# Octonion feed-forward on one core: Down's leftover chunk in three matmuls for four

## The edit

In Down's leftover chunk the low halves' 85 rows are split. Their first 43 rows (`BOTH`) are copied by DMA under the 85 high rows of the same form, with the same rows of the weights copied under the weights: one matmul has 128 rows. The other 42 rows (`TAIL`) of one form (the guest) are copied under the 85 low rows of the form it is paired with (the host), in the weights likewise. A pair of forms that add into the same output then takes three matmuls where it took four: the guest's high rows with its own 43 low ones, the host's high rows (85 only) and the host's low rows with the guest's 42. As written, part 0 is the host's high rows, part 1 the host's low rows with the guest's, part 2 the guest's 128 rows. 21 copies for each group of 256 rows are issued on the queue that loads and stores, and 13 once for the weights. The level moves ahead of the form in the layout of h's operand. The leftover chunk of Down's weights is made first of its three, Down takes this chunk last (except in the last group), and the order of the units and the lists of the other engines are written anew. The power for a later group's variance, one sum of the autocorrelation's fold and some small tiles move too.

```diff
+    BOTH = P - REST
+    TAIL = REST - BOTH
+    HOST = {0: 6, 6: 3, 3: 4, 4: 2, 2: 7, 7: 0, 1: 5, 5: 1, **{f: f + 4 for f in range(8, 12)}, 12: 11, 13: 10, 14: 9, 15: 8}
...
-    STEADY = ("+U10' G01 +U11' G00 U01 +G01 L00 +G00 U00 +U01 L01 +L00 L10 +U00 L11 +L01 N0 +L10 G11 X0 +L11 +N0 +G11 H0 H1 "
+    STEADY = ("+U10' G01 +U11' G00 L00 U01 +G01 +G00 U00 +L00 +U01 L01 L10 +U00 L11 +L01 N0 +L10 G11 X0 +L11 +N0 +G11 H0 H1 "
               "F' G10 *F' X1 N1 +G10 U10 U11 +N1")
...
-        hop = sb("hop", [P, 8, 2 * NJ, 2, P], F16)
+        hop = sb("hop", [P, 8, 2, 2 * NJ, P], F16)
...
+            for rows in (slice(0, BOTH - 1), slice(BOTH - 1, BOTH)):
+                sp.dma_start(wd[REST + rows.start:REST + rows.stop, 0:NSD:2, 2, :], wd[rows, 0:NSD:2, 2, :]).then_inc(w_stacked, 16)
+            for host, guest in GUESTS:
+                sp.dma_start(wd[REST:REST + TAIL, host, 2, :], wd[BOTH:REST, guest, 2, :]).then_inc(w_stacked, 16)
...
+            def stack(g, Y):
+
+                sp.wait_ge(h_ready, h_no[g, 2, Y] + 1)
+                a, b = halves[g, 2]
+                for first, signal in ((NJ + 4 * Y, spec_stacked[g % 2]), (4 * Y, term_stacked[g % 2])):
+                    for rows in (slice(0, BOTH - 1), slice(BOTH - 1, BOTH)):
+                        sp.dma_start(hop[REST + rows.start:REST + rows.stop, a:b + 1:b - a, 0, first:first + 4, :],
+                                     hop[rows, a:b + 1:b - a, 1, first:first + 4, :]).then_inc(signal, 16)
+                    together = 4 if first == NJ else 1
+                    for guest in range(first, first + 4, together):
+                        sp.dma_start(hop[REST:REST + TAIL, a:b + 1:b - a, 1, HOST[guest]:HOST[guest] + together, :],
+                                     hop[BOTH:REST, a:b + 1:b - a, 1, guest:guest + together, :]).then_inc(signal, 16)
...
+            for g in range(2, G - 1):
+                stack(g - 1, sooner(g - 1)[1])
+                store(g - 1, 0)
+                if g + 2 < G:
+                    load_x(g + 2)
+                stack(g, sooner(g)[0])
+                store(g - 1, 1)
...
+                    if c == 2:
+                        if which == 0:
+                            pe.wait_ge(w_stacked, 16 * (6 + len(GUESTS)))
+                            pe.wait_ge(spec_stacked[g % 2], 16 * 9 * (g // 2 + 1))
+                        else:
+                            pe.wait_ge(term_stacked[g % 2], 16 * 12 * (g // 2 + 1))
+                        for part in range(3):
+                            for kind, Y, s, slot, form, guest_slot, guest in pairs:
+                                if kind != which or s // 2 not in banks or s not in spots:
+                                    continue
+                                at = T * (s % 2) + P * Y
+                                dst = last_quarter[:, at:at + P] if spots == (0,) else acc[:, bank[n], s // 2, at:at + P]
+                                half = halves[g, c][t]
+                                if part == 0:
+                                    lhs, rhs = hop[0:REST, half, 0, form, :], wd[0:REST, slot, c, :]
+                                elif part == 1:
+                                    rows = slice(0, REST + TAIL)
+                                    lhs, rhs = hop[rows, half, 1, form, :], wd[rows, slot, c, :]
+                                    if kind == 1 and Y == 1 and slot in TWICE:
+                                        rhs = wtwice[rows, TWICE.index(slot), :]
+                                else:
+                                    lhs, rhs = hop[:, half, 0, guest, :], wd[:, guest_slot, c, :]
+                                last = nc.tensor.matmul(dst, lhs, rhs, start=which == 0 and c == order[0] and s // 2 not in seen,
+                                                        stop=part == 2 and c == order[-1] and Y == 1 and s % 2 == 1,
+                                                        skip_group_check=which == 1)
+                                seen.add(s // 2)
+                        continue
```

More of the change, by code:

```diff
@@ L55, in octonion_ffn_attention_kernel, with stepped @@
     NS, NSD = 24, 26
+    BOTH = P - REST
+    TAIL = REST - BOTH
+    HOST = {0: 6, 6: 3, 3: 4, 4: 2, 2: 7, 7: 0, 1: 5, 5: 1, **{f: f + 4 for f in range(8, 12)}, 12: 11, 13: 10, 14: 9, 15: 8}
+    pairs = []
+    for which, table in enumerate((DOWN_SPECTRAL, DOWN_TERMS)):
+        for Y in range(2):
+            for s in range(4):
+                two = [(slot, form) for q, slot, form in table[Y] if q == s]
+                (guest_slot, guest), (slot, form) = two if HOST[two[0][1]] == two[1][1] else two[::-1]
+                pairs.append((which, Y, s, slot, form, guest_slot, guest))
+    def stepped(first, step, count=2):
+        return slice(first, first + step * (count - 1) + 1, step)
+    GUESTS = ((stepped(11, 4), stepped(0, 4)), (stepped(9, 4), stepped(2, 4)), (stepped(3, 4), stepped(8, 4)), (stepped(1, 4), stepped(10, 4)),
+              (stepped(17, 2), stepped(16, 6)), (stepped(21, 2), stepped(18, 2)), (stepped(25, 1, 1), stepped(18, 1, 1)))
+    TWICE = (19, 21, 23)
     DIRECTS = 2
@@ L149, in octonion_ffn_attention_kernel @@
             spare += [(halves[u[1], c][u[2]], u) for c in range(NC) if (u[1], c) in halves]
-    power_at = {h_no[0, 1, 0]: 2}
-    power_before = {max(h_no[g - 2, 2, 0], h_no[g - 2, 2, 1]) + 1: g for g in range(3, G)}
+    power_at = {h_no[0, 1, 0]: 2, **{max(h_no[g - 2, 2, 0], h_no[g - 2, 2, 1]): g for g in range(3, G)}}
     dot_at = {h_no[g - 1, 2, 0]: g for g in range(2, G)}
@@ L193, in octonion_ffn_attention_kernel @@
         vr = sb("vr", [P, NTILE], F32)
[L194 to L197, removed]
+        twos = sb("twos", [P, 4 * NT], F32)
+        r0, hv, rr, mh = [twos[:, NT * i:NT * i + NT] for i in range(4)]
+        one_half = few[:, 23:24]
         rs = sb("rs", [P, NTILE], F32)
@@ L240, in octonion_ffn_attention_kernel @@
         w_in = [sem(f"w_in{m}") for m in range(3)]; gate_rest = sem("gate_rest"); spread_done = sem("spread_done"); tab_in = sem("tab_in"); out_st = sem("out_st")
+        w_stacked = sem("w_stacked"); spec_stacked = [sem(f"spec_stacked{i}") for i in range(2)]; term_stacked = [sem(f"term_stacked{i}") for i in range(2)]
         const_done = sem("const_done"); padded = sem("padded"); pchain = sem("pchain"); zeroed = sem("zeroed"); row_zero = sem("row_zero"); table_in = sem("table_in")
@@ L269, in operand @@
                 return xop[rows, G % 2, form, level, P * t:P * (t + 1)]
-            return hop[rows, halves[g, c][t], form, level, :]
+            return hop[rows, halves[g, c][t], level, form, :]
         def dot_room(g, t):
@@ L282, in half_of @@
             a, b = halves[g, c]
-            return hop[0:WIDE[c], a:b + 1:b - a, first:first + 4, level, :]
+            return hop[0:WIDE[c], a:b + 1:b - a, level, first:first + 4, :]
         def by_tile(a):
@@ L344, in _ @@
+            for rows in (slice(0, THIRDS), slice(THIRDS, REST)):
+                sp.dma_start(wtwice[rows, :, :], wd[rows, TWICE[0]:TWICE[-1] + 1:2, 2, :]).then_inc(w_stacked, 16)
+            for at, guest in ((slice(0, 3, 2), slice(20, 23, 2)), (slice(1, 2), slice(24, 25))):
+                sp.dma_start(wtwice[REST:REST + TAIL, at, :], wd[BOTH:REST, guest, 2, :]).then_inc(w_stacked, 16)
             sp.wait_ge(slots_done, len(slots_no))
-            sp.wait_ge(eights_done, eights_no["T", 2, 2] + 1)
+            sp.wait_ge(eights_done, eights_no["T", 2, 1] + 1)
@@ new lines, in store @@
+            def store(g, t):
+                k = NT * g + t
+                left = D
+                if k == NTILE - 1:
+                    for i, left in enumerate((D // 2, T)):
+                        sp.wait_ge(part_out, i + 1)
+                        sp.dma_start(out_rows[k, :, left:D >> i], zx[:, t, left:D >> i]).then_inc(out_st, 16)
+                sp.wait_ge(out_done, k + 1)
+                sp.dma_start(out_rows[k, :, 0:left], zx[:, t, 0:left]).then_inc(out_st, 16)
+                if g < G - 1:
+                    sp.wait_ge(out_st, 16 * (k + 1))
+                    sp.dma_start(zx[:, t, :], x_rows[k + NT, :, :]).then_inc(zx_in[t], 16)
@@ new lines, in sooner @@
+            def sooner(g):
+                return (0, 1) if h_no[g, 2, 0] < h_no[g, 2, 1] else (1, 0)
+            for Y in sooner(0):
+                stack(0, Y)
+            load_x(3)
+            store(0, 0)
+            stack(1, sooner(1)[0])
+            store(0, 1)
+            for g in range(2, G - 1):
[5 more added lines that the diff above has]
+                store(g - 1, 1)
@@ L365, in _ @@
+            stack(G - 2, sooner(G - 2)[1])
+            store(G - 2, 0)
+            for Y in sooner(G - 1):
+                stack(G - 1, Y)
+            store(G - 2, 1)
+            for t in range(NT):
+                store(G - 1, t)
             sp.wait_ge(out_st, 16 * NTILE + 32)
@@ L526, in weights @@
                     take_banks(u)
[L527 to L532, removed]
```

(149 more changed lines are left out.)

277 lines of the change are left out of this document (95 added, 182 removed), and 4 rows, old and new, of the table opening.

## The program it belongs to

```python
def oct_ternary_linear(xp, W):          # W (8, out, in), ternary after dequantisation
    M = jnp.einsum('jik,jod->koid', S_OCT, ternary_dequant(W))   # S_OCT: octonion product
    return jnp.einsum('...id,koid->...ko', xp, M)
# x (1, 2048, 1024); w_gate, w_up (8, 341, 128); w_down (8, 128, 341)
xn = layernorm(x)
h = silu(oct_ternary_linear(xn, w_gate)) * oct_ternary_linear(xn, w_up)   # 8 x 341
ffn = oct_ternary_linear(h, w_down)
out = x + autocorrelation_aggregate(xn) + ffn
```

## The kernel as it stood

| what | value |
|---|---|
| time, median of 3 | 570.73 us (568.41 to 570.88) |
| profiled execution, its own time | 570.29 us |
| its span | 568.3 us |
| TensorE busy (matmul / weight load) | 555.0 (98%) / 523.9 us (92%) |
| VectorE / ScalarE / GpSimd busy | 471.2 (83%) / 384.4 (68%) / 466.6 us (82%) |
| matmuls | 6,852, of them Down's 3,072 |
| chain that ended last | TensorE 73%, GpSimd 13%, issue 8% |

### Profiler output for the unedited kernel

The page is one execution under the profiler, slowest core; times in us unless marked ns, Lnnn a source line. Parts: engine busy times, 40 slices in busy tenths (PEclk is TensorE's granted clock), DMA queues, the critical chain, the costliest instruction groups (busy, mean ns, idle before and its releaser), DMA issues.

```text
span 568.3 us, 16773 instructions
## 1 busy us (share of the span) xinstructions
PE 555.0 (98%) x6852; PEld 523.9 (92%) x6852; DVE 471.2 (83%) x1227; ACT 384.4 (68%) x622; POOL 466.6 (82%) x337
## 2 busy tenths in 40 slices
PE   7999999999989999999999999999999999999998
PEld 6899988899979999999999999999999999999997
DVE  4977998795968879888889879988989879975965
ACT  5789889866875578845985578755985484645430
POOL 3517559998997989998989988998989987999950
PEclk9999999999999999999999999999999999999999
DMA  9720201001320030200320040101310011102022
GB/s 208 181 76 2 75 10 68 1 1 40 112 76 1 3 135 16 76 2 38 114 75 2 2 149 25 53 3 40 111 75 2 3 75 40 38 2 76 2 76 77
DMA packets 11880, 30.70 MB, mean 54 GB/s; under 512 B 1994, under 2 KB 5658, under 8 KB 11802
## 3 DMA queue, kind: packets, MB, share of 16 engines
q1 hardware_dynamic: 11802, 29.62, 16.2%
HBM read 21.23 MB, written 8.39 MB: 52 GB/s over the span
## 4 chain that ended last, share of the span: by engine, by line
PE 73%; POOL 13%; issue 8%; DVE 2%; DMA 2%; ACT 1%; SPq 0%; POOLq 0%; ACTq 0%; DVEq 0%
PE acc L568 26%; PE acc L432 15%; PE acc L425 14%; PE acc L442 10%; POOL hop L1889 4%; PE acc L481 4%; POOL hs L1882 2%; POOL hs L1877 2%; POOL hs L1881 2%; PE acc L455 2%; DMA hop<-in_w_gate 2%; PE acc L498 2%; POOL hs L1876 1%; POOL hop L1886 1%; PE acc L511 1%
## 5 line engine op out<-in xcount | busy, mean ns | idle before, releaser
L568 PE MATMUL acc<-wd,hop 128*128 128x128 f16 (+1 forms) x2944 | 169.9, 219 | 0.0
L568 PEld LDWEIGHTS acc<-wd,hop 128*128 128x128 f16 (+1 forms) x2944 | 166.8, 98 | 0.4
L856 ACT ACTIVATE pk<-acc 128x512 f32<-128x512 f32 (+1 forms) x120 | 66.6, 556 | 78.7 <-PE acc L442 29.8
L1886 POOL TENSOR_TENSOR hop<-hx,hop 128x1024 f16<-128x1024 f32 (+1 forms) x46 | 98.2, 2135 | 7.3 <-ACT hop L924 7.3
L1889 POOL TENSOR_TENSOR hop<-hs,hop 128x1024 f16<-128x1024 f32 (+1 forms) x46 | 98.2, 2134 | 6.8 <-ACT hop L934 6.3
L1876 POOL TENSOR_TENSOR hs<-hx 128x512 f32<-128x512 f32 (+1 forms) x47 | 60.3, 1282 | 35.6 <-DVE hx L1441 23.8
L442 PE MATMUL acc<-wl,xop 128*128 128x172 f16 x1024 | 83.4, 237 | 1.8 <-DVE hx L1447 1.6
L1330 DVE TENSOR_TENSOR bd<-acc,pk 128x256 f32<-128x256 f32 (+1 forms) x104 | 40.9, 393 | 48.9 <-ACT pk L856 48.8
L442 PEld LDWEIGHTS acc<-wl,xop 128*128 128x128 f16 x1024 | 77.8, 97 | 3.5 <-DVE hx L1447 2.1
L1881 POOL TENSOR_TENSOR hs<-hs 128x512 f32<-128x512 f32 (+1 forms) x47 | 59.8, 1273 | 3.7
L1882 POOL TENSOR_TENSOR hs<-hs 128x512 f32<-128x512 f32 (+1 forms) x47 | 60.4, 1285 | 0.0
(11 more groups left out here) (202 smaller groups left out, 1070.7 us busy)
## 6 DMA issues: line engine op xcount, KB each, us to landing
xr<-in_x SPq DMA_DIRECT2D x16, 512.0 KB, 4.3
zx<-in_x SPq DMA_DIRECT2D x16, 512.0 KB, 3.6
out_y<-zx SPq DMA_DIRECT2D x15, 512.0 KB, 2.6
hop<-in_w_gate SPq DMA_DIRECT2D x2, 480.0 KB, 9.5
hop<-in_w_up SPq DMA_DIRECT2D x1, 960.0 KB
hop<-in_w_down SPq DMA_DIRECT2D x1, 960.0 KB, 17.3
hop<-in_w_down SPq DMA_DIRECT2D x1, 404.0 KB, 16.8
hop<-in_w_gate SPq DMA_DIRECT2D x2, 192.0 KB, 7.4
```

What stands on the lines that cost most here:

```text
L568: last = nc.tensor.matmul(dst, operand(g, c, t, form, level), wd[0:WIDE[c], slot, c, :], start=which == 0 and c == CHUNKS[0] and s // 2 no ...
L856: nc.scalar.activation(pk[:, q % 2, :, 0:wide], pair[:, :, T:T + wide], ACT.Copy, scale=XS if u[0] == "X" else 1.0).then_inc(copied, 1)
L1886: nc.gpsimd.tensor_tensor(half_of(g, c, 4 * Y, 1), by_tile(h), half_of(g, c, 4 * Y, 0), ALU.subtract).then_inc(h_free, 1)
```

## On the chip

| | before | after |
|---|---|---|
| time, median | 569.76 us (568.41 to 570.88, 4 runs) | 554.54 us (553.78 to 557.16, 4 runs) |
| span of the profiled execution | 568.3 us | 552.0 us |
| TensorE busy | 555.0 us, 6,852 matmuls | 539.7 us, 6,596 matmuls |

The time before is now the median of four executions and not of three.

The account below looks back on a forecast made before the run. TensorE was taken to bound the kernel, with no slack: 570.7 us less 15.7 for 256 matmuls at 61.3 ns gives 555.0, plus 3 charged for copies, GpSimd and the first and last groups: 558.0 us, range 554.5 to 565.5.

Parts of the forecast that it names:

- The main cause: TensorE sets the time, busy all 70.00 us of two steady stretches; one in four of Down's leftover-chunk matmuls goes, 256 fewer.
- the 3 us given back for copies, GpSimd and the last group: Charge of 3 us for keeping GpSimd's chain fed, a later first Down and the last group's wait for copies: 558.
- the start of 570.7 us: Time of the kernel before that the forecast subtracted from: 570.7 - 15.7 = 555.0 us.
- A fuller matmul is free: Down's leftover chunk: the 85-row form costs 61.3 ns, the 128-row form 61.0 ns, so filling empty rows is free on TensorE.
- The price of a matmul: Down's leftover chunk: 62.8 us busy over 1,024 matmuls is 61.3 ns each, so 256 fewer save 15.7 us.
- All of it stands on the path, since the engine has no slack: TensorE: the whole 15.7 us saved shortens the run, 570.7 to 555.0 us, before the 3 us charged.
- 2.4 us once: One of TensorE's few waits over the whole run, listed beside 3.5 us for a constant at the start and small items.
- The fear that the first Down would come late behind the copies of weights: Start of Down: its first unit comes after a longer queue of weight copies; part of the 3 us charged.
- The other side, 575 us through late copies: h's copies land late behind stores, or TensorE idles for GpSimd: some 2.5 us at 8 groups, 20 against 15.7; slower 0.07.

## Looking back

### Why the prediction was right, and where its sum was wrong

The change replaced four matmuls over the leftover chunk of 85 rows by three, with DMA copies that fill the empty rows, and wrote the order of the units anew. The forecast was 558.0 us (554.5 to 565.5), and 554.54 us was measured, 15.2 us less than the 569.76 before. The cause: 256 matmuls fewer on the engine that sets the time gave 11.1 us, and the new order, which takes away one stall of TensorE, gave 4.0.

**The main cause was named rightly, and the time landed in the range partly by luck.** The forecast said that TensorE sets the time and that 256 matmuls fewer shorten its path. In the new order, without any copy, four matmuls for each pair took 565.7 us and three 554.6 us: 11.1 of the 15.2 us. The other 4.0 us are the new order's, with four matmuls, and the forecast had no term for them. Its sum promised 15.7 us for the matmuls, 4.6 more than came, and nothing for the order, where 4.0 came: the two errors cancel but for 0.6 us. What is left between forecast and time, 3.5 us, is the 3 us given back for copies, GpSimd and the last group and 1.0 us by which the start of 570.7 us stood above the median of before, less that 0.6. The time lies 0.04 us inside the range.

**A fuller matmul is free: right.** Before, 96 matmuls over 128 and 85 rows took 55.9 ns each from start to start; after, 24 over 85, 127 and 128 rows took 55.8 ns each. With the copies left out and 85 rows in every matmul, the kernel took 554.6 us, no less than with them, and its steady group 61.69 us against 61.70.

**The price of a matmul was mis-sized.** The sum took busy time over count, as the text beside the profile of before does too, 62.8 us / 1,024 = 61.3 ns, and so 15.7 us. Busy time counts each group's first matmul with its whole latency of 219 ns, and overlaps twice where groups alternate. The starts give 55.9 ns, so 14.3 us.

**"All of it stands on the path, since the engine has no slack" was the step that failed.** In the old order, leaving out the same 256 matmuls gave only 8.3 us, 561.4 us. An engine that is busy 70.00 us of 70 says that nobody was late at that pace, not that nobody would be late at a faster one. In the trace of before, a sum of VectorE that TensorE needs in a steady group was ready at 297.02 us and taken at 297.12, with 0.1 us to spare. In the faster kernel TensorE waited for VectorE 3.3 us once and about 0.6 us in each of four later groups.

**What gave it back was not GpSimd's load, a copy or a queue.** It was the order of ScalarE's list: the copy that VectorE and TensorE need stood behind a normalisation, and that behind a refinement which waited for a power on GpSimd. With this power issued 4.3 us of work earlier and the copy put ahead of the normalisation, the old order of units with three matmuls took 554.3 us in place of 561.4; which of the two moves gave how much with three matmuls was not measured. The other explanation, that GpSimd, busy 65.8 us of 70, holds the group at 62.4 us, fell: with the two moves the group took 61.6 us and GpSimd was busy 66.6 of 70.

**A small item of the list of waits was no small item.** The prediction read "2.4 us once" as negligible. It stood for 2.56 us of lateness and then 1.67 us of matmuls at a lower granted clock (0.75 from 170 to 175 us). Moving only that one power in the kernel before, with its four matmuls, took it from 569.95 to 566.2 us: 3.8 us, nearly as much as the whole new order with four matmuls (4.0 us). The median of before mixes two groups of executions: against those whose mean granted clock was 0.997 the gain is 4.4 us, and against those at 1.00 it is 2.7. The changed kernel issues its powers earlier, refines at the end of the group before, and copies ahead of the normalisation; near 168 us it waits 0.5 us, for ScalarE.

**The 3 us charged for copies, GpSimd and the last group were right in size only as a whole.** Copies cost nothing that shows: 554.5 us with them and 554.6 without, with three matmuls; 566.0 and 565.7 with four. But in the new order the matmuls left out gave 11.1 us of 14.3, so 3.2 us did stay behind. The traces of the new order without copies, with four and with three matmuls, differ by 12.1 us and show 2.2 of the 3.2. TensorE waits 0.5 us once for ScalarE. In each of five groups the transposes of the leftover columns take 1.92 us and not 1.75, behind a weight load that waits for VectorE. The last two groups shorten by 2.42 us where 3.58 was due; they do so without any copy, and by as little (2.37 us) in the old order with its stall mended, so it isn't the last group's copies that hold them. Against this the first Down starts 0.2 us earlier. The other 1.0 us is the difference between these two executions and the medians. The fear that the first Down would come late behind the copies of weights was unfounded: it started at 120.1 us, against 121.3 before.

**The sum that the runs give:** 4.0 us for the new order, and 11.1 us for three matmuls in place of four, are 15.1 us; 15.2 were measured.

**The other side, 575 us through late copies, was far away.** No wait of TensorE that the profile of the changed kernel lists is for a copy of h, and the kernel takes as long without the copies.

**Left open:** which of the new order's moves took away the stall. It moves the power, the refinement and the copy, and also gives VectorE one more unit of matmuls (16, 1.2 us) ahead of the sums in question. The runs show that in the old order the power alone is enough with four matmuls, and power and copy together with three; the moves of the changed kernel weren't undone one at a time.

### What to carry to other kernels

Work removed from a saturated engine is worth its start-to-start time, not its busy time over count, and only as far as its suppliers follow: before counting on all of it, look at how long each wanted result had been ready when the engine took it, because a list of waits shows only those already late (here 0.1 us was to spare in the trace of before, and 1.79 us a group was to be saved). Where one stall stands alone in a trace, follow it back through each engine's program order; here it ended at a 0.7 us instruction of GpSimd that stood behind 4.3 us of other work, and one instruction issued earlier was worth 3.8 us. Copies on a queue with room to spare, whose result is wanted several units later, filled the empty rows of a matmul here at no cost that shows.

### What the runs showed of the hardware

A single wait cost TensorE more than its length. After 2.40 us idle at about 167 us, 16 matmuls of 256 columns took 3.22 us to the next start instead of 1.75, and the granted clock was 0.75 from 170 to 175 us, between the levels of 1.2 and 2.4 GHz. After 3.31 us idle in the old order with three matmuls it was 0.66 there. Waits of 0.6 us in later groups left it at 1.00. The Trainium skill ("TensorE: Matmul & The Clock Gate", section "What's actually happening") says that the throttled clock is the default state and that activity releases it; the fall to the lower level behind these two idle stretches agrees.

The stall costs this in some executions and not in others. The kernel before took 568.4 to 569.7 us in the executions whose mean granted clock was 1.00 and 570.4 to 571.0 in those at 0.997; the old order with three matmuls 560.4 to 560.5 and 562.3 to 562.4. The difference, about 2 us, is near the 1.67 us of slow matmuls that the trace shows; no trace of an execution at 1.00 was kept, so that these had the wait and not the lower clock is inferred. The two kernels of the new order with four matmuls, which lack the stall, showed 1.00 in all ten executions and 565.1 to 566.1 us. The changed kernel has one of four at 557.2 us with a mean granted clock of 1.00, which this doesn't explain.

The copies were not free for the queue that issues them: the trace has 0.63 us or more for each issue, so 21 of them hold it for over 13 us of a group's 61.7. None of that reached TensorE.
